# Weight splits spread over eight steps by tables, rotations placed earlier on POOL, and another order of PE's products in a four-layer mixer with experts

**Trace summary.** How to read it: one execution, slowest core, us unless ns; L and a number is a source line. 1 busy time by engine, 2 the same in 40 slices (tenths; PEclk the granted TensorE clock), 3 DMA queues, 4 the chain that set the end, 5 groups by cost and what they waited for, 6 DMA issues and landing times. The chain is left out here.

```text
span 227.1 us, 3603 instructions; the slowest of 8 cores (224.6 to 227.1 us)
## 1 busy us (share of the span) xinstructions
PE 187.6 (83%) x1186; PEld 165.5 (73%) x1186; DVE 139.1 (61%) x322; ACT 122.2 (54%) x307; POOL 128.4 (57%) x211
## 2 busy tenths in 40 slices
PE   0055299989978869999999999927889999999994
PEld 0055199979977758799799788826778888888882
DVE  0999999898957724755856774716324634634402
ACT  3999477979553687879778787640203003003000
POOL 3858879999953457899999987441004004004000
PEclk9999569999999997999999999995999999999999
DMA  4895000000002860434270000000001101101102
GB/s 83 161 314 201 1 1 3 0 0 3 0 0 40 227 211 4 129 83 157 113 248 7 3 1 0 3 1 0 0 0 49 47 0 45 51 0 42 50 0 92
DMA packets 4385, 13.45 MB, mean 59 GB/s; under 512 B 912, under 2 KB 1296, under 8 KB 4112
## 3 DMA queue, kind: packets, MB, share of 16 engines
q1 hardware_dynamic: 4368, 13.24, 19.5%
HBM read 11.14 MB, written 2.10 MB: 58 GB/s over the span
## 5 line engine op out<-in xcount | busy, mean ns | idle before, releaser
L1575 PE MATMUL banks<-wf,x_hi 128*128 128x512 f32 x128 | 37.5, 410 | 0.0
L737 PE MATMUL k_ps<-xs,ys 128*128 128x128 f32 (+1 forms) x256 | 32.1, 287 | 5.1 <-POOL ys L382 4.3
L737 PEld LDWEIGHTS k_ps<-xs,ys 128*128 128x128 f32 x256 | 31.4, 204 | 5.9 <-issue 5.8
L1575 PEld LDWEIGHTS banks<-wf,x_hi 128*128 128x128 f32 x128 | 24.3, 196 | 5.5
L1045 POOL TENSOR_TENSOR row<-row,kT 128x1024 f32<-128x1024 f32 x4 | 9.5, 2385 | 26.9 <-ACT row L1405 26.9
L1575 PE MATMUL banks<-wf,x_lo 128*128 128x512 f32 x64 | 21.2, 403 | 0.0
L1535 PE MATMUL banks<-y2l,w 128*128 128x256 f32 x64 | 17.3, 418 | 0.7 <-ACT y2l L1353 0.4
L382 POOL TENSOR_TENSOR ys<-w_im,n 128x512 f32<-128x512 f32 x16 | 17.2, 1080 | 0.5
L1030 POOL TENSOR_TENSOR wf<-wf_raw,wf 128x472 fp32r<-128x472 f32 x14 | 17.2, 1253 | 0.5 <-POOL rot L108 0.5
L1362 ACT ACTIVATE s<-banks,b_sb 128x256 f32<-128x256 f32 x32 | 14.3, 474 | 5.6 <-PE banks L1535 5.5
L1025 POOL TENSOR_TENSOR l_rstd<-var,minus_half 128x2 f32<-128x2 f32 x18 | 12.6, 704 | 7.6 <-ACT squares L1331 7.6
(11 more groups left out here) (222 smaller groups left out, 460.4 us busy)
## 6 DMA issues: line engine op xcount, KB each, us to landing
wf_raw<-in_experts SPq DMA_DIRECT2D x6, 708.0 KB, 5.4
out<-row SPq DMA_DIRECT2D x8, 256.0 KB, 2.0
w_raw<-in_experts SPq DMA_DIRECT2D x2, 708.0 KB, 4.9
row<-in_txt SPq DMA_DIRECT2D x2, 512.0 KB, 8.0
w<-in_w_t SPq DMA_DIRECT2D x1, 1024.0 KB, 10.9
w_raw<-in_w_n SPq DMA_DIRECT2D x1, 1024.0 KB, 12.7
kT<-in_row_bias SPq DMA_DIRECT2D x2, 512.0 KB, 7.4
win_sb<-in_win_n SPq DMA_DIRECT2D x1, 512.0 KB, 5.3
```

The source lines that it names most:

```text
L737: mm = pe.matmul(to, y[:, r, part, h:h + 2].rearrange("p h b c -> p (h b c)"), x[:, r, h:h + heads].rearrange("p h b a -> p (h b a)"), sta ...
L1575: mm = pe.matmul(dst[:, half(h)], x, w, start=(start and k == 0), stop=(stop and k == 2))
```

**Starting point.**

| quantity | value |
|---|---|
| median of 3 runs | 229.6 us (229.57 to 229.8) |
| the profiled execution's own time | 228.87 us |
| its span, slowest core (core 0) | 227.1 us |
| spans of the other cores | 224.6 to 225.2 us |
| busy PE / DVE / ACT / POOL | 187.6 / 139.1 / 122.2 / 128.4 us |
| chain that ended last | PE 30%, issue 1%, DVE 0% |

**Task.**

```python
h = concat([s4d_kernel(log_dt, x, B, A), txt], axis=1)      # 16 x 256 x 1024 in all; tokens: 128 of them
# attn: 4 layers of width 128 on layernorm(h)
h1 = layernorm(h) @ Win.T + bin
for each of 4 layers:
    y = silu(layernorm(h1, l1w, l1b))
    h1 = h1 + sconv(y, phazor, last_conv) * sc_lin          # complex decaying recurrence over 256 positions
    y = silu(layernorm(h1, l2w, l2b) @ w1.T + b1)           # 128 -> 512
    h1 = h1 + y @ w2.T + b2                                 # 512 -> 128
h = h + layernorm(h1) @ Wout.T + bout                       # 128 -> 1024
# ffn: experts on layernorm(h)
x = layernorm(h)
w = softmax over the top 2 of x @ gate_w.T (8 experts)
h = h + x @ base_w.T + base_b + 2 * sum_e w_e * (x @ A_e.T) @ B_e.T      # rank 16
```

**Change tried.** The tokens' block takes the growth factor of one step from the table of powers (`grown`) in place of a quotient of tanh, and squares a sine on ScalarE. The layers' rotations are made earlier on POOL, part of them in the first block. The expert matrices lie in another order in memory (Wout first), and tables say in which step each high and low part is split. In even steps PE makes all four hidden blocks ahead of the mixer's product and the back product after it; in odd steps two hidden blocks stand ahead of the mixer's transposes. Filler products (`keep_clock`) are cut from 4 or 8 in the steps 2 to 7 to 3 in steps 4 and 6. The second scaled input's PSUM bank changes. At the handover to the experts, the bias additions and the level of tile 1 take other places. Cut to its core:

```diff
-            issue(dve.tensor_scalar(S(OMT), S(T), -1.0, 1.0, ALU.mult, ALU.add))
+            dve.wait_ge(grown, 1)
+            issue(dve.scalar_tensor_tensor(S(EM1), E, 1.0, S(T), ALU.add, ALU.mult))
...
-            issue(dve.reciprocal(S(Q), S(OMT)))
...
-            issue(dve.scalar_tensor_tensor(S(EM1), S(T), 2.0, S(Q), ALU.mult, ALU.mult))
...
-            issue(dve.tensor_scalar(S(E), S(EM1), 1.0, None, ALU.add))
...
-            mul(TA, S(S2), S(S2))
-            mul(EI, S(EI), S(E))
+            mul(EI, S(EI), E)
+            mul(TA, S(TA), E)
 # tokens' block, POOL
+            double(pool, step, rot, rotation_products, slice(EARLY_LAYERS, DEPTH), EARLY, SEQ // 8)
             row_rstd(1, slice(BATCH, BATCH + 1))
 # layers
             if u < UNITS - 1:
-                return banks[:, 1 if k else 2, 0:SEQ]
+                return banks[:, 7, SEQ:2 * SEQ] if k else banks[:, 2, 0:SEQ]
...
+        HIGHS = {0: (0, 0, 3), 1: (1, 1, 2), 2: (1, 1, 0), 3: (1, 1, 2), 4: (1, 1, 0), 5: (1, 1, 2), 6: (1, 1, 0), 7: (1, 1, 1)}
+        POOL_LOWS = {2: (1, 2), 3: (4, 5, 6), 4: (8, 9, 10), 5: (12, 13, 14), 6: (16, 17, 18), 7: (21, 22), 8: (23,)}
+        DVE_LOWS = {1: 0, 2: 3, 3: 7, 4: 11, 5: 15, 6: 19, 7: 20}
...
 # POOL
-            late = {0: [(slice(EARLY_LAYERS, DEPTH), EARLY, 16), (slice(EARLY_LAYERS, DEPTH), 16, 32)],
-                    1: [(slice(EARLY_LAYERS, DEPTH), 32, 64), (slice(1, 2), 64, SEQ)],
-                    2: [(slice(2, DEPTH), 64, 128)],
-                    3: [(slice(2, 3), 128, SEQ)],
-                    4: [(slice(3, 4), 128, SEQ)]}
+            late = {0: [(slice(EARLY_LAYERS, DEPTH), SEQ // 8, SEQ // 4), (slice(1, 2), SEQ // 4, SEQ // 2),
+                        (slice(2, DEPTH), SEQ // 4, SEQ // 2)],
+                    1: [(slice(1, 2), SEQ // 2, SEQ), (slice(2, 3), SEQ // 2, SEQ)],
+                    2: [(slice(3, 4), SEQ // 2, SEQ)]}
...
-            biased_row(TILES - 1)
-            row_part(0)
+            for n in POOL_LOWS[UNITS]:
+                split_low(n)
+            biased_row(1)
+            row_scale(0)
             row_rstd(0, UNITS + 1)
...
             def slot(t, p, after):
+                pool.wait_ge(low_made, made(t, 1))
+                row_bias(t)
+                if t == 0:
+                    biased_row(2)
                 if after > 0:
-                    row_part(t + 1)
+                    row_scale(t + 1)
+                if t == 0:
+                    biased_row(TILES - 1)
 # VectorE
-                if two is not None:
-                    dve.wait_ge(y2_made, two + 1)
                 dve.tensor_tensor(turned_y, y.unsqueeze(1).to_broadcast([P, 2, SEQ]), rot[:, :, l], ALU.mult).then_inc(turned_y_made, 1)
...
-            row_low(0, 0)
+            row_low(0, 0, [0])
+            row_level(1)
+            row_low(0, 0, [1])
+            residual(1)
             normalize(0, UNITS + 1)
-            row_level(1)
-            residual(1)
 # ScalarE, step i
+                opening, between, closing = HIGHS[i]
+                for _ in range(0 if first_leads(i) else opening):
+                    next_high()
+                if not first_leads(i):
                     scaled_second(two)
+                    for _ in range(between):
+                        next_high()
+                    hidden_silu(two, [0])
...                                            # y, then the rest of hidden_silu
+                for _ in range(closing):
+                    next_high()
+                if i == 3:
+                    wout_sum(0)
+                if i == 5:
+                    wout_sum(1)
+                if i == UNITS - 1:
+                    bias_sum()
-            wout_sum(1)
 # PE, slot
-                base(t, p, [2])
+                early = 3 if t > 0 else 4
+                base(t, p, range(2, early))
                 turn_low(t)
-                base(t, p, [3, 4, 5])
+                base(t, p, range(early, 6))
 # PE, step i
-                if i >= 2:
-                    keep_clock(4 if i == 2 else 8, 7)
                 if first_leads(i):
+                    if i > 2:
+                        keep_clock(3, 6)
                     turn_normal(0, one)
+                    state_before_mix(one)
+                    if two is not None:
+                        turn_normal(1, two)
+                        state_before_back(two)
...
+                        hidden(two)
+                else:
                     turn_normal(1, two)
                     state_before_back(two)
...
+                    hidden(two, range(2))
                     turn_normal(0, one)
+                    hidden(two, range(2, FC))
+                    back(two)
+                    state_before_mix(one)
...
                 center_mix(one)
-                if two is not None and before < FC:
-                    back(two, range(before, FC))
+                if two is not None and first_leads(i):
+                    back(two)
```

More of the change, by code:

```diff
@@ L69 @@
 HALVES = VOC // HALF
-WF_BASE, WF_AG = 0, KC * VOC
-WF_OUT = WF_AG + KC * AG
-WF_B = WF_OUT + VOC
+WF_OUT, WF_BASE = 0, VOC
+WF_AG = WF_BASE + KC * VOC
+WF_B = WF_AG + KC * AG
 N_WF = WF_B + VOC
@@ L200, in tokens_and_projection @@
         g2 = sb(ctx, "g2", [P, TOK, BATCH])
-        small = sb(ctx, "small", [P, 20, TOK])
+        small = sb(ctx, "small", [P, 18, TOK])
         half = sb(ctx, "half", [P, DEPTH])
@@ L258, in tokens_and_projection @@
         mag_made = sem(ctx, "mag_made")
+        grown = sem(ctx, "grown")
         trig_made = sem(ctx, "trig_made")
@@ L289, in tokens_and_projection @@
         CONSTS = 8
+        ONE = NA + NB1 + 1
+        assert POWERS[ONE] == 1
         TURN_STEPS = 2
@@ L367, in tables @@
                 if q == 0:
-                    pool.wait_ge(mag_made, NJ)
+                    pool.wait_ge(grown, 1)
+                    pool.wait_ge(mag_made, NJ - 1)
                 else:
@@ L461, in _ @@
             S = lambda k: small[:, k]
-            X, THETA, K, R, RHO, DT, EAR, T, OMT, EM1, E, S2, ER_, EI, PAR2, AR2, A2, Q, AR, TA = range(20)
+            X, THETA, K, R, RHO, DT, EAR, T, EM1, S2, TA, ER_, EI, PAR2, AR2, A2, Q, AR = range(18)
+            E = mag[:, :, ONE]
             p_im, c_ab = par[:, 1], par[:, 2:4]
@@ L543, in tables @@
                 if q == 0:
-                    dve.wait_ge(mag_made, NJ)
+                    dve.wait_ge(mag_made, NJ - 1)
                     dve.wait_ge(g_made, 2)
@@ L617, in _ @@
         def _(act):
-            X, THETA, K, R, RHO, DT, EAR, T, OMT, EM1, E, S2, ER_, EI = range(14)
+            X, THETA, K, R, RHO, DT, EAR, T, EM1, S2, TA, ER_, EI = range(13)
             act.wait_ge(consts, CONSTS)
@@ L625, in _ @@
             act.activation(small[:, T], small[:, X], ACT.Tanh, scale=0.5).then_inc(act_small, 1)
+            act.activation(mag[:, :, ONE], small[:, X], ACT.Exp).then_inc(grown, 1)
             for j, steps in enumerate(POWERS):
-                if steps > 0:
+                if steps > 0 and j != ONE:
                     act.activation(mag[:, :, j], small[:, X], ACT.Exp, scale=float(steps)).then_inc(mag_made, 1)
@@ L683, in _ @@
             act.wait_ge(dve_small, R_CLAMPED)
+            act.activation(small[:, S2], small[:, R], ACT.Sin, scale=0.5).then_inc(act_small, 1)
             act.activation(small[:, EI], small[:, R], ACT.Sin).then_inc(act_small, 1)
-            act.activation(small[:, S2], small[:, R], ACT.Sin, scale=0.5).then_inc(act_small, 1)
+            act.wait_ge(act_small, 4)
+            act.activation(small[:, TA], small[:, S2], ACT.Square).then_inc(act_small, 1)
             sines(0)
@@ L692, in _ @@
                 act.activation(xT[:, k // 2, 4 * (k % 2):4 * (k % 2) + 4], text_bank[k], ACT.Copy).then_inc(xT_moved, 1)
+            round_turns(1)
             move_bin()
-            round_turns(1)
             group = 0
@@ L809, in layers_and_experts @@
         UNITS = DEPTH * BATCH
-        PIECES = LOADS * SPLITS
-        GROUP = 4
-        assert PIECES == GROUP * (UNITS - 2)
+        assert LOADS == UNITS
         squares = [buf(f"squares{n}", [P, CH, P]) for n in (1, 2)]
@@ L875, in layers_and_experts @@
         late_rows_ps = [banks[:, b] for b in (6, 7)]
-        weights_ps = [banks[:, 6 + k % 2].rearrange("p (c d) -> p c d", d=DIM) for k in range(1 + DEPTH)]
+        weights_ps = [banks[:, b].rearrange("p (c d) -> p c d", d=DIM) for b in (6, 7, 6, 5, 6)]
         def t_ps(k, u):
             if u < UNITS - 1:
-                return banks[:, 1 if k else 2, 0:SEQ]
+                return banks[:, 7, SEQ:2 * SEQ] if k else banks[:, 2, 0:SEQ]
             if k:
@@ L920, in layers_and_experts @@
         row_b_made = sem(ctx, "experts_row_b_made")
+        row_half_made = sem(ctx, "experts_row_half_made")
         y_done = sem(ctx, "experts_y_done")
@@ L954, in layers_and_experts @@
         block = ctx.enter_context(nc.Block())
-        LATE_NEEDED = [0, 4, 6, 7]
+        LATE_NEEDED = [0, 4, 5, 6]
         def halves(i):
```

(121 more changed lines are left out.)

16 lines of the change are left out of this document (6 added, 10 removed).

**After the run.** The edit saved 5.4% of the run time.

| | before | after |
|---|---|---|
| median | 229.7 us (229.57 to 230.42, 4 runs) | 217.54 us (from 217.19) |
| ratio, 95% interval | | 0.946 (0.943 to 0.949) |
| span of the slowest core | 227.1 us | 215.4 us |
| time of the profiled execution | 228.87 us | 217.42 us |

The kernel became 12.2 us faster, 5.4%. The prediction said 221.8 us, with a range down to 218.0: the direction was right, the gain was larger than the range allowed by 0.5 us.

A forecast was written before the change was run, and what follows sets the result against it. The prediction took PE's chain, held at the handover by VectorE's in-order queue, as the bound. Handover -9.0, start -1.3, layers +2.5: 229.6 - 9.0 - 1.3 + 2.5 = 221.8 us, range 218.0 to 226.3 us.

The forecast's parts named there:

- The main cause: Handover from the last layer step to the expert tiles: changes there together give -9.0 us, all on PE's chain to the end.
- The mechanism: Handover: VectorE makes tile 1's level behind a normalization whose scale follows POOL's 2.34 us addition; reordering removes almost all of 5.2 us.
- The price of idle time on PE: Behind the handover stall: 15 matmuls take 5.90 us at a low clock; without idle time, the fast price, 2.4 us less.
- The start's number: Ahead of the first tables: one reciprocal and three smaller VectorE operations leave, one is added; -1.3 us, limited by nearly full POOL.
- Net +2.5 us: Layer steps: no operation saved; even-step gains, odd-step losses, closing sums and a step 1 delay make them 2.5 us longer.
- Back starts after all four blocks: Odd layer steps: y waits behind two hidden blocks and a split, back after four; loss about the even steps' gain or more.
- the sums over Wout: ScalarE's two 1.05 us sums close steps 3 and 5, ahead of the next step's variance; they cost 0.8 us each.
- Even steps gain about 0.5 to 0.9 each: Even layer steps: turned product no longer waits 0.45 us, mixer's product no longer stands behind half of the back product.
- Steps 0 and 1 together: First two layer steps: POOL's rotations delay step 1 by 0.5 us; no change was named for step 0.
- The strongest way to slower: Layers: fewer PE fillers, clock halved through most of the last six steps, about 1.5 us each; near 232.5 us; slower 0.03.

**Why the prediction missed: the handover right, the layers wrong in sign.**

**The main cause was forecast.** The 12.2 us gain is mostly the handover from the layers to the expert tiles, where PE no longer idles for the level of tile 1. With the handover alone changed in the old kernel, the time fell from 229.5 to 220.4 us, 9.1 us; the prediction had 9.0. With VectorE's and POOL's orders of before put back in the new kernel (the fourth base chunk ahead of the transpose kept), it rose from 217.5 to 225.1 us; 5.2 us of stall and 2.4 us of slow matmuls, together 7.6, had been counted.

**The mechanism held.** VectorE worked its queue in order, and the level that PE waited 5.2 us for stood behind a normalization whose scale POOL made only after a 2.34 us addition. Reordering VectorE alone gave 224.7 us: PE's wait for the low-rank input in the first slot grew from 1.39 to 2.62 us, as VectorE waited 2.81 us for POOL's scale. The change also moved POOL's addition and put a fourth base chunk ahead of that input's transpose; how the two share the rest was not measured.

**The price of idle time on PE held.** Behind the stall 15 matmuls took 5.90 us. With 20 filler products in the stall and the level as late as ever, those 15 took 3.76 us and the kernel 227.4 us, 2.1 us less than before; 2.4 had been forecast. In the old kernel PE had nothing to do from 149.3 to 154.5 us; the granted clock read 1.00 over 150 to 152 us, 0.50, the level of 1.2 GHz, over 153 to 159, and 1.00, the level of 2.4 GHz, from 160 on. The Trainium skill, "TensorE: Matmul & The Clock Gate", Part 1, says that an idle array drops to the lower of these clocks and a busy one gets the higher; the trace agrees.

**The start's number held.** One reciprocal and three smaller operations fewer and one more on VectorE: forecast 1.3 us, found 1.3 us (the second block begins at 69.5 us in place of 70.8). No run isolated it, and why it is 1.3, which the prediction put down to a nearly full POOL, stays open; part of it may be luck.

**The step that failed is the layers' term, "Net +2.5 us".** On the slowest cores of the two profiles the layers took 1.6 us less, not 2.5 more, which is the whole miss of 4.3 us but for 0.2. On a core of each whose granted clock stayed 1.00 they took 1.0 us less, 64.0 in place of 65.0; the other 0.6 goes with the late DMA below. The printed terms do not give 2.5 either: with even and odd steps cancelling, three closing sums of 0.8 and the 0.5 of step 1 are 2.9. The parts:

- "Back starts after all four blocks", with odd steps losing as much as even ones gain, and the sums over Wout costing 0.8 each on top. The prediction's text does not name the wait, but its sum had the fourth hidden block wait for the second silu. The code has it wait for the first, `j - 2` with j = 3 counting one silu. Odd steps lost 0.75 us each in steps 3 and 5, and 0.3 in step 7, not 1.3 to 1.7. With the assumed wait put in, the kernel took 219.5 us, and steps 3 and 5 lost 1.3 us each against the old kernel, the low end of the forecast; so this misreading is 1.9 us of the miss. ScalarE's closing sums are in that: in step 3 the next variance starts 0.9 us after the back product has ended.
- "Even steps gain about 0.5 to 0.9 each". They gained 0.9, 1.3 and 1.3 us in steps 2, 4 and 6. The prediction counted 0.45 us, the idle time ahead of VectorE's product of y with the rotations (the turned product), which waited for FFN work on ScalarE. But a weight split also stood between y and that product. In step 4 before, y was finished at 109.71 us, the split at 110.01, and the turned product started at 110.46, 0.75 us behind y; after, it starts 0.10 us behind y, and the split stands behind the mixer's products. So 0.65 us went where 0.45 were counted, 0.3 came from y being ready earlier in the step, and 0.3 from the stretch behind the turned product, where the mixer's product no longer stands behind the back product. This reading is from the traces; no run isolated it.
- Steps 0 and 1 together: forecast +0.5, found +0.1. On the old kernel's slowest core ScalarE idled 1.40 us for the DMA of the bias at the end of step 0, and the step took 0.7 us more than on most other cores. The bias sum now stands in step 7, and step 0 takes 8.8 us on all eight cores; the prediction had left this out. Step 1 lost 0.8 us where 0.5 was forecast.

**The strongest way to slower did not come about.** It was that fewer fillers would let the clock fall through the layers. The granted clock stayed 1.0 in steps 2 to 7. With the fillers cut alone in the old kernel it also stayed 1.0 on a core without the delay told below, and that core's steps 2 to 7 took 0.5 us less, against 1.7 us less in the changed kernel; which leaves most of what these steps gained to the new order of products or the new places of the splits; no run takes these two apart.

**What to carry to other kernels.**

Where PE waits for a tiny operation, look at what stands ahead of it in its engine's queue, and ahead of that in the next engine's; moving one queue alone may only move the wait. Price the idle time of PE twice, as time and as slower matmuls behind it. When an operation moves ahead, price it from the moment its own input is ready to its old start, with whatever else its engine did in between, and not by the idle time of its row alone. Count a semaphore's values out before a pipelined step is summed. Compare cores of like clock before a difference of a microsecond is given a cause.

**What the hardware showed that was not expected.**

With the fillers cut alone in the old kernel, one VectorE subtraction of 128x472 with two inputs in SBUF took 5.92 us on one core, until 0.5 us after POOL's last operation, where the same one took 1.28 us on another core. It had started 0.4 us into an unbroken run of POOL's operations on both. The kernel was 3.9 us slower than before, by its slowest core. The Trainium skill, "SBUF — State Buffer", section "SBUF: two separate sides", says that VectorE operations with two SBUF inputs and GpSimd's that read SBUF share a pair of ports, which is held exclusively for an instruction while the other engine blocks. The trace agrees that VectorE is held up, but here it was held through the rest of four POOL operations in a row (3.49 us for three, 2.38 for the fourth), not through one. That the port is the cause is read from the times; no run tests it.

On which cores step 1 ran at the low clock differed within one execution. Before, seven cores took 7.5 us for it, and the slowest, whose PE had idled 1.97 us at its start where another core had idled 1.25, took 9.05 at a granted clock of 0.81. After, PE idled 2.2 us there on two cores looked at, one of which kept the clock at 1.00 and took 8.3 us while the other fell to 0.83 and took 9.9; five of the eight cores took 9.5 to 9.9 us. The metric is that of the slowest core, so such a lottery is part of it.
